# Gated cross-attention with routed experts: heads laid two by 64 dims, rotary partners exchanged by DMA, score matmuls of 154 columns, expert tiles in reverse order

**Trace summary.** The page is one execution under the profiler, slowest core; times in us unless marked ns, Lnnn a source line. Parts: engine busy times, 40 slices in busy tenths (PEclk is TensorE's granted clock), DMA queues, the critical chain, the costliest instruction groups (busy, mean ns, idle before and its releaser), DMA issues. The chain is left out here.

```text
span 956.3 us, 27002 instructions
## 1 busy us (share of the span) xinstructions
PE 864.4 (90%) x8022; PEld 659.4 (69%) x8023; DVE 661.6 (69%) x1751; ACT 592.9 (62%) x1655; POOL 634.0 (66%) x622
## 2 busy tenths in 40 slices
PE   6899998999999999999999998349999999999991
PEld 6678877778778778878878776326665666666660
DVE  4678899898998898899899999624443434434430
ACT  4478877878877877878878876224444444444440
POOL 2646667677768768767867765525667666667652
PEclk9899999999999999999999999769999999999996
DMA  7203222222221231231221221127778777887982
GB/s 233 67 22 84 64 72 57 63 51 74 62 67 59 63 90 33 67 88 32 76 79 32 70 74 26 39 53 121 127 123 128 120 127 122 121 131 127 121 118 34
DMA packets 169467, 79.28 MB, mean 83 GB/s; under 512 B 129674, under 2 KB 162146, under 8 KB 169410
## 3 DMA queue, kind: packets, MB, share of 16 engines
q1 hardware_dynamic: 153730, 59.87, 27.3%
q0 software_dynamic: 15680, 18.69, 13.1%
HBM read 36.57 MB, written 18.29 MB: 57 GB/s over the span
## 5 line engine op out<-in xcount | busy, mean ns | idle before, releaser
L629 ACT ACTIVATE e<-bank,nmx 128x77 f32<-128x77 f32 x512 | 123.6, 326 | 87.0 <-DVE nmx L785 86.4
L1165 POOL DMA_INDIRECT out_dram<-wql,pair x71 | 112.7, 1587 | 68.8 <-issue 52.4
L1127 POOL TENSOR_TENSOR ql<-qp,qh 128x512 bf16<-128x512 f32 x64 | 78.9, 1233 | 70.8 <-ACT qh L666 69.9
L1115 POOL TENSOR_TENSOR qt<-qs,cst 128x512 f32<-128x512 f32 x64 | 83.1, 1298 | 52.9 <-ACT qs L704 41.2
L791 DVE TENSOR_TENSOR pTl<-bank,pTh 77x512 bf16<-77x512 f32 x128 | 86.9, 679 | 24.8 <-ACT pTh L621 24.5
L1153 POOL DMA_INDIRECT wkh<-xn_rows,pair x71 | 72.8, 1025 | 36.1 <-issue 19.8
L621 ACT ACTIVATE pTh<-bank 77x512 f16<-77x512 f32 x128 | 76.1, 594 | 18.3 <-PE bank L443 16.4
L443 PE MATMUL bank<-cst,e 128*77 128x128 f32 x512 | 77.8, 275 | 2.0 <-ACT e L629 2.0
L390 PE MATMUL bank<-kbd,qh 128*128 128x308 f16 x256 | 76.0, 297 | 2.2 <-DMA kbd<-kst 2.2
L390 PE MATMUL bank<-woh,oTh 128*128 128x256 f16 x256 | 69.7, 272 | 8.2 <-DVE xres L833 7.9
L1145 POOL DMA_INDIRECT pair_list<-rec,adr x64 | 65.7, 1026 | 16.0 <-issue 11.3
(11 more groups left out here) (219 smaller groups left out, 3067.1 us busy)
## 6 DMA issues: line engine op xcount, KB each, us to landing
stage<-in_L_ffn_w_kernel_dram SPq DMA_DIRECT2D x32, 256.0 KB
kbd<-kst SPq DMA_DIRECT2D x128, 38.5 KB
xin<-in_x_dram SPq DMA_DIRECT2D x16, 256.0 KB
stage<-in_L_ffn_wo_kernel_dram SPq DMA_DIRECT2D x16, 256.0 KB
xres<-in_x_dram SPq DMA_DIRECT2D x16, 256.0 KB
out_dram<-xres SPq DMA_DIRECT2D x16, 256.0 KB, 2.2
xn_rows<-xn SPq DMA_DIRECT2D x16, 256.0 KB, 2.2
cin<-in_ctx_dram SPq DMA_DIRECT2D x16, 77.0 KB
```

What stands on the lines that cost most here:

```text
L629: last = nc.scalar.activation(e[:, j % 2, cols], bS[j % 2][:, cols], ACT.Exp, bias=nmx[:, j % 2, h:h + 1])
L1115: Q.tensor_tensor(qt2[:, :, :], qs[:, ::-1, :], sines, ALU.mult).then_inc(s["qt2_done"], 1)
L1127: Q.tensor_tensor(ql[:, g, :, :], qp[:, :, :], qh[:, g, :, :], ALU.subtract).then_inc(s["q_ready"], 1)
L1165: Q.indirect_dma_start(out, bass.IndirectOffsetOnAxis(pair[:, kk, 0:1], 0), yw[:, kk % 4, :], None, compute_op=ALU.add).then_inc(s[f"scatt ...
```

**Old kernel.**

| what | value |
|---|---|
| time, median of 3 runs | 960.79 us |
| the profiled execution: its own time, its span | 958.22 us, 956.3 us |
| mean granted TensorE clock | 0.974 |
| busy share of PE, DVE, POOL, ACT | 90%, 69%, 66%, 62% |
| PE busy in tenths, 40 slices | 6899998999999999999999998349999999999991 |
| DVE busy in tenths, 40 slices | 4678899898998898899899999624443434434430 |

**Task.**

```python
# x (16, 256, 256), ctx (16, 77, 256); D = 256, 16 heads of 64 dims, 8 experts of hidden size 512, top 2
def xattn(q_in, k_in, v_in, lens, ...):                  # all three pass a layer norm first
    q = rope(heads(q_in @ Wq + bq))
    k = rope(heads(k_in @ Wk + bk))
    v = heads(v_in @ Wv + bv)
    scores = einsum('bhqd,bhkd->bhqk', q, k) / sqrt(64)
    scores = where(arange(77) < lens, scores, -inf)
    out = einsum('bhqk,bhkd->bhqd', softmax(scores), v)
    return merge(out) @ Wo + bo

def rope(x):                                             # pairs (2i, 2i+1) are turned together
    rot = stack([-x[..., 1::2], x[..., 0::2]], -1).reshape(x.shape)
    return x * cos + rot * sin

def ffn(x, gate, w0, w1, wo):                            # each token: its best 2 of 8 experts
    w, idx = top_k(x @ gate, 2)
    h = silu(x @ w0[n]) * (x @ w1[n])                    # for each expert n
    return sum over the token's experts of softmax(w)[n] * (h @ wo[n])

x = x + tanh(g_xattn) * xattn(layernorm(x), ctx, ctx, lens, ...)
x = x + tanh(g_ffn) * ffn(layernorm(x), gate, w0, w1, wo)
```

**Modification.**

1. Layout: a set of 128 partitions now holds two heads by 64 dims (even dims in the upper 64 partitions, odd dims in the lower), so the weights are permuted when they are split, `kbd` has 154 columns in place of 308, and the scores of a unit are two halves of 154 columns, with one contraction each. The matmul that starts the bank with the mask keeps its 308 columns.
2. Rotary turn: a pair now lies in two partitions 64 apart. Two DMAs (64 partitions each) copy `qs` to `qsw` with the halves exchanged, for each of the 4 groups of a batch element, and two more copy `ks` to `ksw`, for each of 2 halves. GpSimd multiplies the copies by the sines, for the queries one step later than before. VectorE adds the two parts in the same step as before.
3. The bias of queries and keys is put in the new order by 16 small DMAs at the start, and the constants come in four DMAs.
4. The second half of the keys and of the values, the expert weights and the records have other steps.
5. The last batch element's records have buffers of their own.
6. The expert tiles run in reverse order, so that the padding tiles are the first ones.

The diff, cut to its core (the splitting of the weights follows the same permutation):

```diff
...
+PW = 2 * SK
...
+        bqp, bkp = sb("bqp", [P, 2 * G], f32), sb("bkp", [P, 2 * G], f32)
...
-        kbd, kst = sb("kbd", [P, 2, 2, 2, 2, GW], f16), sb("kst", [P, 2, 2, 2, SK], f16)
+        kbd, kst = sb("kbd", [P, 2, 2, 2, 2, PW], f16), sb("kst", [P, 2, 2, 2, SK], f16)
+        qsw, ksw = sb("qsw", [P, 2, S], f32), sb("ksw", [P, 2, 2, SK], f32)
...
-        adr = sb("adr", [P, T * TOPK], i32)
+        adr2 = sb("adr", [P, 2, T * TOPK], i32)
-        tok, rec = sb("tok", [P, T * TOPK], f32), sb("rec", [P, T * TOPK, 2], i32)
+        tok, rec2 = sb("tok", [P, T * TOPK], f32), sb("rec", [P, 2, T * TOPK, 2], i32)
...
         Q_AT = ((2, 1), (4, 1), (6, 1), (0, 0))
-        K_AT = ((3, 1), (7, 1))
-        V_AT = ((5, 1), (1, 0))
+        K_AT = ((3, 1), (5, 1))
+        K_TURN, K_SPLIT, K_PLACE = ((5, 1), (7, 1)), ((6, 1), (1, 0)), ((6, 1), (1, 0))
+        V_AT = ((7, 1), (1, 0))
         X_AT, C_AT = (1, 1), (2, 1)
-        HI_AT, LO_AT, RECORDS_AT = (2, 4, 5), (3, 6, 6), {7: (0,), 0: (1,), 1: (2,), 2: (3,)}
+        HI_AT, LO_AT, RECORDS_AT = (2, 4, 4), (3, 5, 6), {7: (), 0: (0,), 1: (1,), 2: (2,), 3: (3,)}
...
+        def swap_halves(sp, to, frm, name):
+
+            for at in (0, P // 2):
+                sp.dma_start(to[at:at + P // 2, :], frm[P // 2 - at:P - at, :]).then_inc(s[name], 16)
+
...
-            for half, rel in due(b, j, K_AT, 2):
+            for g, rel in due(b, j, Q_AT, 1):
+                c = b + rel
+                wait(sp, "p0_free", turn(P0, f"Q{g}", b, rel) + 1)
+                swap_halves(sp, qsw[:, :, :].rearrange("p r s -> p (r s)"), qs[:, :, :].rearrange("p r s -> p (r s)"), "q_swapped")
+            for half, rel in due(b, j, K_PLACE):
 
                 c = b + rel
                 wait(sp, "k_lo", c * 2 + half + 1)
-                for h in range(HG):
-                    rows = slice(h * 32, h * 32 + 32)
-                    sp.dma_start(kbd[rows, half, :, :, :, h * SK:(h + 1) * SK].rearrange("p w g a k -> p (w g a) k"),
+                for at in range(0, P, 32):
+                    rows, u = slice(at, at + 32), at // 32 % 2
+                    sp.dma_start(kbd[rows, half, :, :, :, u * SK:(u + 1) * SK].rearrange("p w g a k -> p (w g a) k"),
                                  kst[rows, :, :, :, :].rearrange("p w g a k -> p (w g a) k")).then_inc(s["k_placed"], 16)
+            for half, rel in due(b, j, K_AT, 1):
+                c = b + rel
+                wait(sp, "p1_free", turn(P1, f"K{half}", b, rel) + 1)
+                swap_halves(sp, ksw[:, :, :, :].rearrange("p g r k -> p (g r k)"), ks[:, :, :, :].rearrange("p g r k -> p (g r k)"), "k_swapped")
             if j == 3 and has(b + 1) and has(b + 2):
 
                 wait(sp, "p0_full", turn(P0, "Tx", b, 1) + 1)
...
-            sp.dma_start(cst[:, :], const).then_inc(s["const_in"], 16)
+            sp.dma_start(cst[:, 0:C_SINN], const[:, 0:C_SINN]).then_inc(s["const_in"], 16)
+            sp.dma_start(cst[:, C_SIN + S:], const[:, C_SIN + S:]).then_inc(s["const_in"], 16)
+            for at, col in ((0, C_SINN), (P // 2, C_SIN)):
+                sp.dma_start(cst[at:at + P // 2, C_SINN:C_SINN + S], const[at:at + P // 2, col:col + S]).then_inc(s["const_in"], 16)
...
+            for n, to, frm in ((2, bqp, bqc), (3, bkp, bkc)):
+                sp.wait_ge(s["bias_ready"], n)
+                for a in range(2):
+                    for h in range(HG):
+                        at = a * 64 + (h % 2) * 32
+                        sp.dma_start(to[at:at + 32, h // 2::2], frm[h * 32:h * 32 + 32, a::2],
+                                     allow_slow_non_contiguous=True).then_inc(s["bias_put"], 16)
...
-                    wait(pe, "k_placed", (b * 2 + g // 2 + 1) * HG * 16)
+                    wait(pe, "k_placed", (b * 2 + g // 2 + 1) * 4 * 16)
                 cols = slice(t * P, (t + 1) * P)
-                for a in range(2):
-                    last = mm3(pe, dst, qh[:, g, a, cols], ql[:, g, a, cols], kh[:, g // 2, g % 2, a, :], kl[:, g // 2, g % 2, a, :],
-                               False, a == 1, check=False)
+                for pr in range(2):
+                    last = mm3(pe, dst[:, pr * PW:(pr + 1) * PW], qh[:, g, pr, cols], ql[:, g, pr, cols],
+                               kh[:, g // 2, g % 2, pr, :], kl[:, g // 2, g % 2, pr, :], False, True, check=False)
                 last.then_inc(s["scores_done"], 1)
...
-            for half, rel in due(b, j, K_AT, 2):
+            for half, rel in due(b, j, K_SPLIT):
...
-                wait(act, "kt2_done", c * 2 + half)
+                wait(act, "k_swapped", (c * 2 + half) * 2 * 16)
                 for i in range(4):
                     g, a = 2 * half + i // 2, i % 2
                     last = nc.scalar.activation(ks[:, i // 2, a, :], bP1[:, i * SK:(i + 1) * SK], ACT.Identity,
-                                                bias=bkc[:, 2 * g + a:2 * g + a + 1])
+                                                bias=bkp[:, 2 * g + a:2 * g + a + 1])
...
+                wait(act, "q_swapped", (c * G + g) * 2 * 16)
                 wait(act, "qt2_done", c * G + g)
                 for a in range(2):
                     last = nc.scalar.activation(qs[:, a, :], bP0[:, a * S:(a + 1) * S], ACT.Identity,
-                                                bias=bqc[:, 2 * g + a:2 * g + a + 1])
+                                                bias=bqp[:, 2 * g + a:2 * g + a + 1])
...
-            act.wait_ge(s["bias_ready"], 3)
+            act.wait_ge(s["bias_put"], 256)
...
+            which = int(isinstance(c, int) and c == B - 1)
+            rec, adr = rec2[:, which], adr2[:, which]
             wait(dve, "route2", c * NR2 + 4)
             V.tensor_reduce(rk[:, :, :].rearrange("p t s -> p (t s)"), prod[:, :, :, :].rearrange("p t s n -> p (t s) n"), AX.X, ALU.add).then_inc(s["route2"], 1)
-            wait(dve, "list_out", c * 16 * T * TOPK)
+            if not which:
+                wait(dve, "list_out", c * 16 * T * TOPK)
...
+            dve.wait_ge(s["bias_ready"], 1)
+            V.tensor_scalar(bqc[:, :], bqc[:, :], DH ** -0.5, None, ALU.mult).then_inc(s["bias_ready"], 1)
             dve.wait_ge(s["qk_bias_ps"], 2)
             V.tensor_tensor(bkc[:, :], bkc[:, :], bV[:, 0:2 * G], ALU.add).then_inc(s["bias_ready"], 1)
-            dve.wait_ge(s["bias_ready"], 1)
-            V.tensor_scalar(bqc[:, :], bqc[:, :], DH ** -0.5, None, ALU.mult).then_inc(s["bias_ready"], 1)
...
-            link(V.tensor_scalar(tabe[:, :], etf[:, :], float(NE - 1), float(KC), ALU.min, ALU.mult))
-            link(V.tensor_tensor(tabc[:, :], clf[:, :], jcol, ALU.add))
+            link(V.tensor_scalar(tabe[:, :], etf[:, ::-1], float(NE - 1), float(KC), ALU.min, ALU.mult))
+            link(V.tensor_tensor(tabc[:, :], clf[:, ::-1], cst[:, C_J:C_J + TILES][:, ::-1], ALU.add))
             new, old = slice(1, TILES), slice(0, TILES - 1)
-            link(V.tensor_tensor(firstf[:, new], etf[0:1, new], etf[0:1, old], ALU.subtract))
-            link(V.tensor_tensor(firstf[:, new], firstf[:, new], cmpb[0:1, old, NE - 1], ALU.add))
+            etr, padr = etf[0:1, :][:, ::-1], cmpb[0:1, :, NE - 1][:, ::-1]
+            link(V.tensor_tensor(firstf[:, new], etr[:, old], etr[:, new], ALU.subtract))
+            link(V.tensor_tensor(firstf[:, new], firstf[:, new], padr[:, new], ALU.add))
             link(V.tensor_scalar(firstf[:, new], firstf[:, new], 0.0, 16.0, ALU.is_gt, ALU.mult))
...
-            for half, rel in due(b, j, K_AT, 1):
-                c = b + rel
-                wait(pool, "p1_free", turn(P1, f"K{half}", b, rel) + 1)
+            for g, rel in due(b, j, Q_AT, 2):
+                c = b + rel
+                wait(pool, "q_swapped", (c * G + g + 1) * 2 * 16)
+                wait(pool, "qp_done", c * G + g)
+                Q.tensor_tensor(qt2[:, :, :], qsw[:, :, :], sines.unsqueeze(1).broadcast_to([P, 2, S]), ALU.mult).then_inc(s["qt2_done"], 1)
+            for half, rel in due(b, j, K_TURN):
+                c = b + rel
+                wait(pool, "k_swapped", (c * 2 + half + 1) * 2 * 16)
                 wait(pool, "kp_done", c * 2 + half)
-                Q.tensor_tensor(kt2[:, :, :, :], ks[:, :, ::-1, :], sines[:, :, 0:SK].unsqueeze(1).broadcast_to([P, 2, 2, SK]),
-                                ALU.mult).then_inc(s["kt2_done"], 1)
-            for half, rel in due(b, j, K_AT, 1):
+                Q.tensor_tensor(kt2[:, :, :, :].rearrange("p g a k -> p (g a) k"), ksw[:, :, :, :].rearrange("p g a k -> p (g a) k"),
+                                sines[:, 0:SK].unsqueeze(1).broadcast_to([P, 4, SK]), ALU.mult).then_inc(s["kt2_done"], 1)
+            for half, rel in due(b, j, K_TURN):
 
                 c = b + rel
...
-            for g, rel in due(b, j, Q_AT, 1):
-                c = b + rel
-                wait(pool, "p0_free", turn(P0, f"Q{g}", b, rel) + 1)
-                wait(pool, "qp_done", c * G + g)
...
```

(68 more changed lines are left out.)

**Predicted.** The prediction took TensorE (PE) and VectorE to bound the attention together. From 960.8 us it took 20 for narrow matmuls, added 4 for bias DMAs and took 8.5 for tile order and record buffers: 936.3 us, range 917 to 951.

**Effect.** The edit cost 9.7% of the run time.

The changed kernel takes 1054.59 us (median of 4 runs, 1052.81 to 1055.2) against 961.07 us before: 1.0971 times as long, 95% interval 1.0952 to 1.099. The forecast was 936 us.

The account below looks back on a forecast made before the run.

Parts of the forecast that it names:

- TensorE and VectorE bound the attention together, and 40% of TensorE's saving reaches the end: Attention: narrower score matmuls save 50 us of TensorE over 128 units; 40% counted as reaching the end, -20 us.
- The exchange delays GpSimd's product by a step; the queries have steps to spare, so nothing: Rotary turn in the attention: GpSimd's product comes a step later, still ahead of the scores; counted as nothing.
- The rival that the forecast named as the strongest: VectorE's rotary sum stalls 0.6 us behind GpSimd's product in 64 groups: +38 us, 974 us; slower by over 0.2%: 0.06.
- Bias DMAs +4 us: Start of the kernel: 16 small bias DMAs hold up the first queries, estimated at +4 us.
- Padding tiles first, -8 us: Expert tiles: with full tiles last, the final scatter follows its product at once; less the padding's cost at the start, -8 us.
- The last records' own buffers: Last batch element's records: buffers of their own save time, -0.5 us.

**Why the prediction was wrong.**

**The main cause.** The changed kernel is 9.7% slower because the change moves GpSimd's rotary work and the work on keys and values to other steps, where it holds up VectorE and the engines that wait for VectorE, and because it puts one exchange behind a DMA that waits. With the exchange left out and everything in its old step, the kernel with narrow matmuls took 960.7 us, as before (961). GpSimd's query product one step later added 26.3 us, the new steps of keys, values, expert weights and records 24.3 us, and the two together 62.2 us. The exchange on top made it 1054.6 us (31.7 us more), of which 28.9 us went when the keys' exchange was issued ahead of the other half's placing.

**"TensorE and VectorE bound the attention together, and 40% of TensorE's saving reaches the end" (20 of 50 us): wrong.** The saving itself was as forecast: matmuls of 154 columns start 0.065 to 0.07 us apart, those of 308 did so 0.13 us apart. None of it reached the end. With the narrow matmuls and all old steps, a batch element took 36.04 us against 35.24, and the whole attention 560.2 us against 553.6; that kernel only drew level because the expert tiles in reverse order gave 8 us back. The clearest evidence is the kernel before with four of the six score matmuls of each unit left out: TensorE had 67 us less to do, and the kernel became 13 us slower. TensorE's 95% of busy time in the attention was no sign that it set the pace. VectorE's idle time per batch element stayed (3.00 us before, 3.26 with fewer and 3.16 with narrow matmuls), so it wasn't idle for want of matmuls, as the forecast had it. The trace of the kernel before already said so: of VectorE's 34 us of idle time in 100 to 500 us, 0.6 end with TensorE and 21.3 with ScalarE.

```profile
DVE pTl L791 <- ACT pTh L621: 13.8, 12, 1.4
DVE oTl L813 <- ACT oTh L636: 7.5, 46, 0.2
DVE nmx L785 <- issue: 2.2, 10, 0.2
DVE nmx L785 <- PE bank L392: 0.6, 1, 0.6
```

What made the batch element longer in both kernels with less work for TensorE is one VectorE instruction, the queries' product with the cosines. Its group in 100 to 500 us before, with four of six score matmuls left out, and with narrow matmuls and old steps:

```profile
L848 DVE TENSOR_TENSOR qt<-qs,cst 128x512 f32<-128x512 f32 x46 | 37.7, 820 | 0.0
```

```profile
L848 DVE TENSOR_TENSOR qt<-qs,cst 128x512 f32<-128x512 f32 x44 | 52.3, 1189 | 0.0
```

```profile
L869 DVE TENSOR_TENSOR qt<-qs,cst 128x512 f32<-128x512 f32 x45 | 45.9, 1020 | 0.0
```

Per batch element that is 1.5 us more of the 1.60 us by which the second grew, and 0.8 of the 0.80 of the third. In both, once in most batch elements, the instruction came while two or three instructions of GpSimd ran without a pause, and ended only behind them.

**What sets the pace: VectorE, with GpSimd in its way.** The forecast took VectorE's work as fixed. It isn't: the same instructions summed to 37.08 us per batch element before and 40.25 after, and the idle time between them rose from 3.00 to 6.14. Together that is 6.3 of the 6.5 us by which a batch element grew, about half each. That the two add up would hold for any engine; that VectorE's instructions became longer is the finding. Groups of VectorE in 100 to 500 us, before and after (the mean in ns of one stands behind the busy time):

```profile
L860 DVE TENSOR_SCALAR vv<-mv 128x2 f32<-128x2 f32 x12 | 3.1, 256 | 0.4
L940 DVE TENSOR_SCALAR rec<-den,tgf 128x2 f32<-128x2 f32 x11 | 2.4, 214 | 0.0
L927 DVE TENSOR_SCALAR den<-ed 128x2 f32<-128x2 f32 x11 | 1.7, 158 | 0.0
L791 DVE TENSOR_TENSOR pTl<-bank,pTh 77x512 bf16<-77x512 f32 x91 | 61.7, 678 | 14.0 <-ACT pTh L621 13.8
```

```profile
L890 DVE TENSOR_SCALAR vv<-mv 128x2 f32<-128x2 f32 x10 | 11.7, 1170 | 0.3
L973 DVE TENSOR_SCALAR rec<-den,tgf 128x2 f32<-128x2 f32 x9 | 5.7, 634 | 0.0
L957 DVE TENSOR_SCALAR den<-ed 128x2 f32<-128x2 f32 x9 | 4.9, 550 | 0.0
L821 DVE TENSOR_TENSOR pTl<-bank,pTh 77x512 bf16<-77x512 f32 x79 | 53.4, 677 | 18.9 <-ACT pTh L648 18.9
```

Two elements per partition take 1.17 us in place of 0.26. The timelines of VectorE and GpSimd with the new steps and no exchange show what they wait for:

```profile
389.09 1.17 DVE L881 TENSOR_SCALAR vv<-mv 128x2 f32<-128x2 f32 x1
389.09 1.15 POOL L1157 TENSOR_TENSOR w1l<-stage,w1h 128x512 f32 x1
```

The tiny instruction ends when GpSimd's does (390.26 and 390.24 us). `pTl` and `nmx`, which read PSUM, kept their 677 and 464 ns in every kernel. The Trainium skill, in "SBUF — State Buffer", section "Who interferes with whom", says that VectorE and GpSimd share one pair of SBUF ports as an exclusive lock: a VectorE instruction with two SBUF inputs (against one of GpSimd that reads SBUF), or in a two-port mode, which tensor_scalar can enter, competes for it, whoever issues first holds it for the whole instruction, and the other fully blocks; a VectorE instruction with at most one SBUF input outside those modes doesn't compete. The traces agree with that: 1.17 us for the tensor_scalar `vv`, 677 ns as before for `pTl`.

**"The exchange delays GpSimd's product by a step; the queries have steps to spare, so nothing": wrong, and the costliest single term of the sum.** Spare steps before the scores say that the data will be there in time. They don't say whom the work meets in its new step. That alone was worth 26.3 us, measured without any exchange DMA. The new steps of keys, values, expert weights and records had no term in the sum at all; they cost 24.3 us alone and brought the total of moved steps to 62.2.

**The rival that the forecast named as the strongest** was placed well and mis-sized. It had VectorE stall 0.6 us in each of the 64 groups, behind GpSimd's product, and 974 us. With only this product a step later and no exchange, VectorE's sum of the two parts waited 0.20 us a group and took 977 ns in place of 740, some 0.43 us a group together:

```profile
L864 DVE TENSOR_TENSOR qp<-qt 128x512 f32<-128x512 f32 x43 | 42.0, 977 | 8.4 <-POOL qt L1128 8.4
```

In the changed kernel that direct wait is 7.0 us in 39 groups (0.18 us each); the rest of the cost ran through the durations of VectorE's other instructions and through ScalarE, which waited 20.9 us in 400 for the product before it could overwrite `qs`. The forecast also left out the order in SyncE's queue, where GpSimd stood idle 5.6 us per batch element, of which 2.6 us are the issue time of the placing ahead.

**"Bias DMAs +4 us": a little too small.** Issuing 16 of them took 10.4 us. The first unit came 8.6 us later than before in the changed kernel, and 4.4 to 6.0 us later in the four kernels without an exchange, so the estimate for the bias alone was near.

**"Padding tiles first, -8 us": right.** The stage from its first gather to the end took 319.0 us in place of 327.9. The last records' own buffers, forecast at -0.5 us, show 0.1 us between the attention and that gather.

**The clock** is no cause that the runs show, but its share isn't separated either. The granted clock in 100 to 500 us fell from 1.00 to 0.94 in the changed kernel. It was 0.99 in the kernel with narrow matmuls and all old steps, which gained nothing, and 0.98 and 0.99 in the two with one group of steps moved, which lost 26.3 and 24.3 us. With both groups moved it was 0.94, so some of the 11.6 us beyond the sum of the two may come from it.

What stays open: how the 24.3 us of the moved keys and values divide among their items. TensorE's wait for the placed keys (1.6 us per batch element where only keys and values were moved) and VectorE's wait for `vh` (12.7 us in 400 in the changed kernel, none before) are two of them. They weren't taken apart. No run kept the new steps and took GpSimd out of VectorE's way, so how much of the loss is the blocking and how much is results that come later is not shown. What the narrow matmuls are worth in the changed kernel, against wide ones there, has no measured time. And since the idle half and the lengthened half of the loss feed each other, their shares are an account and not a measured effect of each.

**What to carry to other kernels.**

Before counting on a saving on the busiest engine, take work away from it and see whether the end moves; a busy share of 95% proved nothing here, and less work there even cost 1.4%. Then read which engine's result ends the waits of the second busiest one. Where VectorE and GpSimd both work from SBUF in a tight schedule, a moved GpSimd instruction has two prices, its own lateness and the VectorE instructions it stops; look at the mean duration of VectorE's smallest instructions. In a queue that issues in order, put the transfer that another engine waits for ahead of the one that still waits itself.

**What the runs showed of the hardware.**

- A VectorE instruction can be held back by several GpSimd instructions in a row: 2.96 us in place of 0.68, through three of them. A pause of 0.08 us between two of them was enough for it to get in, and then GpSimd's next one took 1.51 us in place of 1.16; the ten short cases at this place in the kernel before all had a pause of 0.07 to 0.12 us, and the long ones none.
- An exchange of partition halves by two SBUF to SBUF DMAs of 64 partitions each costs SyncE 1.1 us to issue (both together), and the profile gives 2.4 us from issue to landing for 128 KB. 12 such DMAs per batch element, issued early enough, cost at most a few us in all (1025.7 against 1022.9 us).
- Small strided DMAs cost 0.65 us each to issue (16 in 10.4 us), no less than the 38.5 KB placings (0.66 us).
